# Keys of an attention block split once and spread by DMAs over even and odd rows, with normalising on VectorE and a new order of the work

## Chip, cores and metric

The kernel runs on all 8 cores of one Trainium2 chip, without traffic between the cores. Its time is the device time in microseconds (us) of the slowest core. TensorE (PE) multiplies and transposes, VectorE (DVE), ScalarE (ACT) and GpSimd (POOL) work elementwise, SyncE (SP) issues most DMAs, and ScalarE can issue some too.

## What is computed

For each of 32 batch rows (128 tokens, 256 features, 16 heads of 16) the reference computes a cross attention A and a self attention block B, with a mixture of experts behind it:

```python
x = x + tanh(g_xattn[0]) * xattn(layernorm(x), ctx, ctx, mask, Wq..., Wo, bo)
# xattn: q, k, v projections; scores = q k^T / sqrt(16), masked; softmax; times v; times Wo
x = x + tanh(g_ffn[0]) * ffn(layernorm(x), ...)
# ffn: rope on q and k inputs; causal attention B with scale 1/sqrt(16); out projection;
#      u = layernorm(x + attn) * ln1_w + ln1_b; gates = softmax(u @ gate_w.T), top 2 of 8;
#      v = u + sum of the two experts' outputs times their gates; layernorm(v) * ln2_w + ln2_b
```

All inputs are float32. Products that need precision are made of split numbers: a value is held as a high part rounded to a shorter format (fp32r) and the low rest, and three products (high by high, high by low, low by high) are added.

## The kernel before

Each core has 4 batch rows, called tiles t = 0 to 3. A tile goes through attention A, then attention B, then the experts; the work of the tiles is interleaved. Nothing schedules this at run time: each engine has a program, a long list of calls such as `maxima("A", 2, 0)` (attention, tile, score bank), and it waits on semaphores inside the calls. So the order of the work is written out by hand, once per engine, and an engine that waits holds up all that stands behind it in its list.

Scores of one tile and attention fill four PSUM banks of 4 heads each. TensorE first adds the mask (`seed`), which waits until all 16 exponentials of the attention before have left the banks, and then adds the three split products (`scores`). DVE takes the row maxima of each bank (`maxima`), ACT computes the exponentials (`exponentials`, 4 per bank), TensorE transposes them (`transpose_probs`), ACT copies the transposed bank to SBUF (`probs_copy`), and TensorE multiplies with the values (`attend`). The other four banks are shared by all projections and transposes; the table WORK_USES gives each use its bank, and a use waits until the one before it in the bank was read (`take_work`, FREED_BY).

The keys of two heads share 32 partitions. So that a product meets one head alone, each key tile is stored twice, with the rows of the other head set to zero. Before, three engines did that: DVE added the bias and multiplied with `head_mask` (`keys`, twice the size), ACT rounded the result to the high part (`keys_high`, 128x512), and POOL subtracted to get the low part (`keys_low`, 128x512).

POOL also normalises x and y (`normalise`, used by `apply_x` and `apply_y`), and computes the root in `inverse_root`, the first two of the four quarter sums of the softmax (`sum_quarters`), the masks and the low parts of the expert weights (`expert_low`). SP issues all large loads one behind the other at the start, the experts' weights (`load_experts(0)`, `load_experts(1)`, 1 MB each) as the last of them. ACT rounds these weights in eight pieces: `expert_high(0)` is the first, and it waits for the whole first load (`ld_e0`).

## Time and profile before

| what | value |
|---|---|
| median of 3 runs | 124.82 us (124.65 to 124.91) |
| the profiled execution | 124.75 us |
| its span on the slowest core | 123.0 us |
| busy: PE, DVE, ACT, POOL | 106.5, 87.9, 79.5, 88.1 us |

The span runs from the first to the last instruction of the slowest core; 1.75 us of the execution's time lie around it. Busy time of PE is that of its matmuls, whose ends are modelled and overlap with the next one's start. An engine's rows give the start, the busy time, the instruction and, in brackets, the idle time before it with what ended it.

### The profile page before, as it was taken

The page shows a single profiled execution, that of the slowest core. Times are in us where ns is not written, and L with a number is a line of the kernel's source. Part 1 is how long each engine was busy: PE and PEld are TensorE (multiplying, and loading weights), DVE is VectorE, ACT ScalarE, POOL GpSimd, SP SyncE. Part 2 cuts the span into 40 slices and gives each one's busy share as a digit, 9 for nine tenths or more (in the row PEclk, how much of TensorE's full clock was granted, in tenths as well). Part 3 has the DMA queues.
Part 4 walks back from the last instruction along what each step waited for, and adds up shares of the span by engine and source line. Part 5 has one row for each costly group of instructions (what it writes and reads, how often), then busy time and mean ns, then how long its engine had stood idle before and what let it go on. Part 6 is the DMA issues. An engine that isn't in the chain of part 4 may idle for free.

```text
span 123.0 us, 3162 instructions; the slowest of 8 cores (121.9 to 123.0 us)
## 1 busy us (share of the span) xinstructions
PE 106.5 (87%) x1086; PEld 81.7 (66%) x1086; DVE 87.9 (71%) x233; ACT 79.5 (65%) x295; POOL 88.1 (72%) x148
## 2 busy tenths in 40 slices
PE   7978995899659989997989989999999999999700
PEld 2546993787449757785769758867867787778500
DVE  6135995365456685857596779958998998998863
ACT  2132898799929999899999979999983200120000
POOL 6357998999799899999999799999994802031020
PEclk9999999999999999999999999999999999999995
DMA  3799999992000000000000000000000010001101
GB/s 100 189 250 280 225 217 255 339 312 93 0 11 0 0 0 5 0 0 3 5 0 0 5 0 0 0 5 0 0 5 5 0 38 5 0 0 48 43 0 43
DMA packets 4207, 7.63 MB, mean 62 GB/s; under 512 B 728, under 2 KB 2400, under 8 KB 3936
## 3 DMA queue, kind: packets, MB, share of 16 engines
q1 hardware_dynamic: 3760, 7.23, 21.1%
q10 hardware_dynamic: 432, 0.20, 0.7%
q8 instruction: 9, 0.15, 0.5%
q14 instruction: 6, 0.05, 0.1%
HBM read 6.91 MB, written 0.52 MB: 60 GB/s over the span
## 4 chain that ended last, share of the span: by engine, by line
POOL 38%; DVE 23%; PE 15%; issue 10%; DMA 6%; ACT 3%; SPq 2%; POOLq 1%; DVEq 0%
DVE scratch L1015 11%; POOL normed L1212 7%; PE bank L287 6%; DMA x_in<-in_x 6%; POOL inv_sums L1315 5%; POOL k_lo L1307 4%; POOL scratch L1296 3%; POOL scratch L1317 3%; POOL base L1281 2%; PE bank L294 2%; ACT probs L683 2%; PE bank L411 2%; POOL inv_sums L1323 2%; POOL rstd_B L1208 2%; PE bank L299 2%
## 5 line engine op out<-in xcount | busy, mean ns | idle before, releaser
L693 ACT ACTIVATE probs_t<-bank 128x512 f32<-128x512 f32 x32 | 19.9, 671 | 2.4 <-PE bank L411 2.4
L683 ACT ACTIVATE probs<-bank,neg_max_A 128x128 f32<-128x128 f32 x64 | 20.6, 422 | 0.4 <-DVE neg_max_A L931 0.3
L683 ACT ACTIVATE probs<-bank,neg_max_B 128x128 f32<-128x128 f32 x64 | 20.6, 413 | 0.2 <-DVE neg_max_B L931 0.2
L411 PE MATMUL bank<-ident,probs 128*128 128x128 f32 x128 | 19.1, 278 | 1.0 <-ACT probs L683 0.6
L411 PEld LDWEIGHTS bank<-ident,probs 128*128 128x128 f32 x128 | 14.1, 140 | 4.5 <-issue 2.6
L1015 DVE SCALAR_TENSOR_TENSOR scratch<-bank,gates,scratch 128x256 f32<-128x256 f32 x32 | 15.3, 479 | 2.0 <-issue 0.3
L294 PE MATMUL bank<-w_experts_hi,u_hi 128*128 128x512 f32 x32 | 14.1, 439 | 0.1
L931 DVE TENSOR_REDUCE neg_max_B<-bank 128x4 f32<-128x512 f32 x16 | 10.3, 680 | 4.3 <-PE bank L402 4.3
L294 PE MATMUL bank<-w_experts_hi,u_lo 128*128 128x512 f32 x32 | 12.7, 396 | 0.0
L294 PE MATMUL bank<-w_experts_lo,u_hi 128*128 128x512 f32 x32 | 12.6, 395 | 0.0
L1315 POOL TENSOR_TENSOR inv_sums<-probs 128x256 f32<-128x256 f32 x16 | 11.8, 739 | 0.6
L931 DVE TENSOR_REDUCE neg_max_A<-bank 128x4 f32<-128x512 f32 x16 | 10.2, 679 | 1.3 <-PE bank L402 1.3
L1206 POOL TENSOR_SCALAR var_eps<-mean_var 128x1 f32<-128x1 f32 x8 | 1.5, 192 | 13.2 <-DVE mean_var L856 12.9
L1307 POOL TENSOR_TENSOR k_lo<-scratch,k_hi 128x512 fp32r<-128x512 f32 x8 | 10.4, 1294 | 0.4 <-ACT k_hi L672 0.2
L1265 POOL TENSOR_TENSOR w_experts_lo<-w_experts_f,w_experts_hi 128x512 fp32r<-128x512 f32 x8 | 10.2, 1285 | 0.1
L926 DVE SCALAR_TENSOR_TENSOR scratch<-bank,cols,head_mask 128x256 f32<-128x256 f32 x16 | 7.0, 476 | 4.6 <-POOL head_mask L1224 2.9
L430 PE MATMUL bank<-probs_t,values 128*32 128x128 f32 x256 | 10.1, 278 | 0.0
L683 ACT ACTIVATION_READ_ACCUMULATOR probs<-bank,neg_max_A 128x1 f32 x32 | 8.9, 279 | 0.0
L683 ACT ACTIVATION_READ_ACCUMULATOR probs<-bank,neg_max_B 128x1 f32 x32 | 8.8, 275 | 0.0
L1317 POOL TENSOR_TENSOR scratch<-inv_sums 128x128 f32<-128x128 f32 x16 | 7.5, 468 | 1.3
L430 PEld LDWEIGHTS bank<-probs_t,values 128*32 128x32 f32 x256 | 6.1, 109 | 2.5 <-issue 1.9
L672 ACT ACTIVATE k_hi<-scratch 128x512 fp32r<-128x512 f32 x8 | 5.6, 697 | 2.8 <-DVE scratch L926 2.8
(125 smaller groups left out, 270.3 us busy)
## 6 DMA issues: line engine op xcount, KB each, us to landing
w_experts_f<-in_experts SPq DMA_DIRECT2D x2, 1024.0 KB, 16.0
rows_B<-in_rows_B SPq DMA_DIRECT2D x1, 772.0 KB, 12.1
x_in<-in_x SPq DMA_DIRECT2D x4, 128.0 KB, 7.2
out<-x_in SPq DMA_DIRECT2D x4, 128.0 KB, 1.7
ctx_t<-in_ctxT SPq DMA_DIRECT2D x3, 128.0 KB, 7.4
rows_A<-in_rows_A SPq DMA_DIRECT2D x1, 257.0 KB, 7.6
w_Ak<-in_Ak SPq DMA_DIRECT2D x1, 256.0 KB, 3.2
w_Aq<-in_Aq SPq DMA_DIRECT2D x1, 256.0 KB, 6.6
```

What stands on the lines that cost most here:

```text
L294: done = pe.matmul(out_ap, l, r, start=n == 0, stop=n == len(terms) - 1)
L411: done = pe.transpose(bank[:, i * P:(i + 1) * P], probs[prob_slot(tag, t)][:, b * GROUP + i, :], ident[:])
L430: done = pe.matmul(bank[strip:strip + STRIP, c * P:(c + 1) * P], values[t][:, head_of(b, i), :], probs_t[prob_slot(tag, t)][:, b * GROUP + ...
L683: done = act.activation(probs[prob_slot(tag, t)][:, n, :], score_banks[b][:, i * P:(i + 1) * P], ACT.Exp, bias=neg_max[tag][t][:, n:n + 1] ...
L693: act.activation(probs_t[prob_slot(tag, t)][:, b * GROUP:(b + 1) * GROUP, :].rearrange("p h q -> p (h q)"), work_bank(f"{tag}_pt{b}", t)[: ...
L931: dve.tensor_reduce(neg_max[tag][t][:, b * GROUP:(b + 1) * GROUP], score_banks[b][:].rearrange("p (h k) -> p h k", k=P), AXIS_X, ALU.max, ...
L1015: dve.scalar_tensor_tensor(out=moe[t][e % 2], in0=work_bank(f"pair{e // 2}", t)[:, (e % 2) * EMBED:(e % 2 + 1) * EMBED], scalar=gates[t][: ...
L1212: pool.tensor_scalar(normed[t][:], src[t][:], mean_var[n][t][:, 0:1], rstd[n][t][:], ALU.subtract, ALU.mult).then_inc(sem[signal], 1)
L1265: pool.tensor_tensor(experts_lo[:, :, cut], experts_f[stage][:, :, at * EMBED:(at + 1) * EMBED], experts_hi[:, :, cut].bitcast(F32), ALU.s ...
L1307: pool.tensor_tensor(k_lo[t][:], k_heads[t], k_hi[t][:].bitcast(F32), ALU.subtract).then_inc(sem[tag + "_kl"], 1)
L1315: pool.tensor_tensor(half_sums[t], exps[:, :, 0:P // 2], exps[:, :, P // 2:P], ALU.add).then_inc(sem[tag + "_half"], 1)
L1317: pool.tensor_tensor(quarter_sums[t][:, b * GROUP:(b + 1) * GROUP, :], half_sums[t][:, :, 0:P // 4], half_sums[t][:, :, P // 4:P // 2], AL ...
```

## The change

1. Keys. ACT now reads the projected keys from PSUM and adds the bias while it rounds (`keys_high`, two 128x128 halves), DVE makes the low part from the same bank (`keys_low`, two halves), and both lie compactly in `scratch`. Two DMAs of 64 rows each (`spread_keys`) then copy the even rows into one half of `k_masked` and the odd rows into the other; the rest of `k_masked` was set to zero once by DVE (`zero_masked`, 128x1024 per tile). The columns of the projections are interleaved by head for that, and the scale goes into the copies of x and of the roped tile. ACT issues the DMAs of tiles A 0 and A 1, SP those of the other six. `head_mask`, the DVE `keys` and the POOL `keys_low` are gone.
2. `normalise` moves from POOL to DVE.
3. All orders and WORK_USES are new. On SP the loads of the experts stand behind `spread_keys("A", 3)`. On TensorE all 18 warm-up matmuls stand at the start, ahead of `A_k(0)`.
4. `scores` waits for the DMAs (`A_km0` and so on, 32 each) instead of for the split.

```diff
-        k_hi, k_lo = (per_tile(f"k_{part}", [P, CHUNKS, 2, P], F32R) for part in ("hi", "lo"))
+        k_masked = per_tile("k_masked", [P, 2, 2, CHUNKS, P], F32R)
+        k_hi, k_lo = ([a[:, :, part] for a in k_masked] for part in range(2))
...
+            def spread_keys(tag, t):
+
+                sp.wait_ge(sem[tag + "_kl"], CHUNKS * (t + 1))
+                if tag == "A":
+                    sp.wait_ge(sem["c_masked"], t + 1)
+                for odd in range(2):
+                    sp.dma_start(k_masked[t][odd:P:2, odd].bitcast(F32), keys[t][odd:P:2].bitcast(F32)).then_inc(sem[f"{tag}_km{t}"], 16)
...
+            spread_keys("A", 2)
+            spread_keys("A", 3)
+            load_experts(0)
+            load_experts(1)
+            spread_keys("B", 0)
...
-                    pe.wait_ge(sem[tag + "_kh"], t + 1)
-                    pe.wait_ge(sem[tag + "_kl"], t + 1)
+                    pe.wait_ge(sem[f"{tag}_km{t}"], 32)
...
             def keys_high(tag, t):
-                act.wait_ge(sem[tag + "_kf"], CHUNKS * (t + 1))
-                act.activation(k_hi[t][:], k_heads[t], ACT.Copy).then_inc(sem[tag + "_kh"], 1)
+                act.wait_ge(sem[tag + "_k_mm"], t + 1)
+                if t == 0:
+                    act.wait_ge(sem["c_cols"], 2)
+                for c in range(CHUNKS):
+                    act.activation(keys[t][:, 0, c, :], work_bank(tag + "_k", t)[:, c * P:(c + 1) * P], ACT.Identity,
+                                   bias=k_col[tag][:, c:c + 1]).then_inc(sem[tag + "_kh"], 1)
...
+            def keys_low(tag, t):
+
+                dve.wait_ge(sem[tag + "_kh"], CHUNKS * (t + 1))
                 for c in range(CHUNKS):
+                    dve.scalar_tensor_tensor(out=keys[t][:, 1, c, :], in0=work_bank(tag + "_k", t)[:, c * P:(c + 1) * P],
+                                             scalar=k_col[tag][:, c:c + 1], in1=keys[t][:, 0, c, :].bitcast(F32), op0=ALU.add,
+                                             op1=ALU.subtract).then_inc(sem[tag + "_kl"], 1)
...
+            zero_masked(0)
+            bf16_constants()
+            zero_masked(1)
+            zero_masked(2)
             zero_values()
             stats_x(0)
+            zero_masked(3)
+            apply_x(0)
+            keys_low("A", 0)
...
-            apply_x(0)
-            head_columns()
```

On ACT, the first rounding of expert weights (w_experts_hi) stood behind the exponentials of A 2, the high keys of B 0 (k_hi) and three copies of transposed probabilities (probs_t). In the kernel before:

```order
L672 ACTIVATE k_hi<-scratch 128x512
L646 ACTIVATE normed_t<-bank 128x256
L693 ACTIVATE probs_t<-bank 128x512 x3
L683 ACTIVATE probs<-bank,neg_max_A 128x128 x8
L646 ACTIVATE o_t<-bank 128x256
L698 ACTIVATE inv_sums<-bank 128x256
L683 ACTIVATE probs,sums_A<-bank,neg_max_A 128x128 x8
L672 ACTIVATE k_hi<-scratch 128x512
L693 ACTIVATE probs_t<-bank 128x512
L667 ACTIVATE q_hi<-bank,cols 128x128 x4
L693 ACTIVATE probs_t<-bank 128x512 x2
L717 ACTIVATE w_experts_hi<-w_experts_f 128x2x256
```

The same stretch after the change, from the last exponentials of A 1 and the high keys of A 3 (now written to scratch) on:

```order
L708 ACTIVATE probs,sums_A<-bank,neg_max_A 128x128 x4
L688 ACTIVATE scratch<-bank,cols 128x128 x2
L718 ACTIVATE probs_t<-bank 128x512 x2
L742 ACTIVATE w_experts_hi<-w_experts_f 128x2x256
L723 ACTIVATE inv_sums<-bank 128x256
L718 ACTIVATE probs_t<-bank 128x512
L659 ACTIVATE o_t<-bank 128x256
L708 ACTIVATE probs<-bank,neg_max_A 128x128 x8
L688 ACTIVATE scratch<-bank,cols 128x128 x2
L680 ACTIVATE q_hi<-bank,cols 128x128 x2
L708 ACTIVATE probs,sums_A<-bank,neg_max_A 128x128 x8
```

The first `expert_high` now stands two copies behind the high keys of A 3, ahead of all exponentials of A 2.

On SP, what is issued behind the weights of B, in the kernel after the change (w_experts_f are the two loads of the experts):

```order
L224 DMA w_Bo<-in_Bo 128x512
L271 DMA gate_f<-in_gate_w 128x16
L246 DMA k_masked<-scratch 64x512 [waits s_c_masked,s_A_kl]
L246 DMA k_masked<-scratch 64x512
L246 DMA k_masked<-scratch 64x512 [waits s_c_masked,s_A_kl]
L246 DMA k_masked<-scratch 64x512
L238 DMA w_experts_f<-in_experts 128x2048 x2
L246 DMA k_masked<-scratch 64x512 [waits s_B_kl]
```

The experts' loads, which waited for nothing that is computed, now stand behind two waits for low keys of DVE, those of tiles A 2 and A 3.

On DVE, the head of the program up to the first low keys. Before:

```order
L1030 MEMSET values 128x512 x4
L854 BN_STATS stats_A<-x_in 128x6
L856 BN_AGGR mean_var_A<-stats_A 128x2
L926 SCALAR_TENSOR_TENSOR scratch<-bank,cols,head_mask 128x256 x2
L1026 CAST ident_bf<-ident 128x128
```

After:

```order
L1069 MEMSET k_masked 128x1024
L1062 CAST ident_bf<-ident 128x128
L1069 MEMSET k_masked 128x1024 x2
L1066 MEMSET values 128x512 x4
L881 BN_STATS stats_A<-x_in 128x6
L883 BN_AGGR mean_var_A<-stats_A 128x2
L1069 MEMSET k_masked 128x1024
L899 TENSOR_SCALAR normed<-x_in,mean_var_A,rstd_A 128x256
L961 SCALAR_TENSOR_TENSOR scratch<-bank,cols,scratch 128x128 x2
```

Three zeroings of 128x1024 now stand ahead of the first statistics, a fourth behind them, and the normalising behind that.

## Rows read from the trace of the kernel before

**Rows 1.** The page: busy time of PE, and the chain that ended last by engine.
```profile
PE 106.5 (87%) x1086; PEld 81.7 (66%) x1086; DVE 87.9 (71%) x233; ACT 79.5 (65%) x295; POOL 88.1 (72%) x148
POOL 38%; DVE 23%; PE 15%; issue 10%; DMA 6%; ACT 3%; SPq 2%; POOLq 1%; DVEq 0%
```

**Rows 2.** Stretches: length, busy us of PE, PEld, DVE, ACT, POOL, clock, DMA.
```profile
13.00:40.00 27.00, 22.60 (x270) 18.63 (x268) 16.88 (x43) 22.95 (x95) 24.43 (x38) 1.00 0.57 158
...
40.24:91.10 50.86, 47.94 (x590) 37.22 (x581) 38.71 (x99) 48.80 (x181) 47.28 (x70) 1.00 0.01 2
41.76:116.20 74.44, 71.36 (x706) 55.55 (x706) 60.31 (x165) 51.28 (x190) 53.52 (x85) 1.00 0.02 5
```

**Rows 3.** Groups of instructions: POOL's work on keys and its normalising of y.
```profile
L1307 POOL TENSOR_TENSOR k_lo<-scratch,k_hi 128x512 fp32r<-128x512 f32 x8 | 10.4, 1294 | 0.4 <-ACT k_hi L672 0.2
...
L1212 POOL TENSOR_SCALAR normed<-x,mean_var_B,rstd_B 128x256 f32<-128x256 f32 x4 | 4.9, 1228 | 0.2
```

**Rows 4.** Timelines of DVE and PE in the first 12 us.
```profile
0.97 2.11 DVE L1030 MEMSET values<- 128x512 f32 x4 [0.97 <-PEq L1498]
4.05 0.43 DVE L854 BATCH_NORM_STATS2 stats_A<-x_in 128x6 f32<-128x256 f32 x1 [0.97 <-DMA x_in<-in_x]
...
0.83 4.03 PE L308 MATMUL bank<-const-bfloat16-1.0 128*128 128x512 bf16 x11 [0.83 <-PEq L1498]
...
11.55 0.39 PE L402 MATMUL bank<-k_hi,q_hi 32*128 32x256 f32 x4
```

**Rows 5.** DMA: issues (KB, us to landing); queues in 4:8 us; packets in 8:12.
```profile
out<-x_in SPq DMA_DIRECT2D x4, 128.0 KB, 1.7
...
mask_u<-in_mask ACTq DMA_DIRECT2D x1, 64.0 KB, 6.8
...
q1 hardware_dynamic: 509, 0.71, 70.7%
q10 hardware_dynamic: 143, 0.07, 8.0%
...
DMA packets 880, 1.12 MB, mean 279 GB/s; under 512 B 98, under 2 KB 574, under 8 KB 880
```

**Rows 6.** An issue on ACT's queue, and the stretch in which only experts' weights move.
```profile
1.71 0.45 ACTq L726 DMA_DIRECT2D mask_u<-in_mask  x1
...
25.00:27.00 2.00, 2.00 (x18) 1.60 (x11) 1.40 (x4) 2.00 (x12) 2.00 (x2) 1.00 1.00 344
```

**Rows 7.** ACT: its timeline at three places, and its busy time in two stretches.
```profile
13.28 1.14 ACT L683 ACTIVATE probs<-bank,neg_max_A 128x128 f32<-128x128 f32 x4 [0.26 <-DVE neg_max_A L931]
...
29.10 0.79 ACT L672 ACTIVATE k_hi<-scratch 128x512 fp32r<-128x512 f32 x1
...
36.25 0.38 ACT L646 ACTIVATE o_t<-bank 128x256 f32<-128x256 f32 x1 [2.56 <-PE bank L299]
...
13.28:29.62 16.34, 15.11 (x63) 1.00 0.91 252
29.62:40.24 10.62, 8.06 (x33) 1.00 0.02 7
```

**Rows 8.** PE: queries of A 3, the first scores of B 0, its last two matmuls.
```profile
36.05 1.06 PE L287 MATMUL bank<-normed_t,w_Aq 128*128 128x128 f32 x8
...
41.76 0.39 PE L402 MATMUL bank<-k_hi,q_hi 32*128 32x256 f32 x4 [0.15 <-DVE q_lo L915]
...
115.56 0.40 PE L294 MATMUL bank<-w_experts_lo,u_hi 128*128 128x512 f32 x1
115.80 0.39 PE L294 MATMUL bank<-w_experts_hi,u_lo 128*128 128x512 f32 x1
```

**Rows 9.** The tail: DVE's last operations, and the clock while PE is idle.
```profile
115.45 2.83 DVE L1015 SCALAR_TENSOR_TENSOR scratch<-bank,gates,scratch 128x256 f32<-128x256 f32 x5
...
119.91 0.48 DVE L886 SCALAR_TENSOR_TENSOR normed<-scratch,mean_var,rows_B 128x256 f32<-128x256 f32 x1 [0.95 <-POOL rstd L1208]
...
120.00:121.00 1.00, 0.00 (x0) 0.00 (x0) 0.88 (x2) 0.00 (x0) 0.00 (x0) 0.50 0.00 0
```

More of the change, by code:

```diff
@@ L27 @@
 SCALE = HEAD_DIM ** -0.5
+ROOT_SCALE = SCALE ** 0.5
 EPS = 1e-5
@@ L539, in tensor_program @@
             scores("A", 3, 1)
-            transpose_probs("B", 0, 3)
+            B_rope_t(1)
+            attend("A", 2, 3)
+            transpose_probs("B", 0, 2)
+            B_k(1)
+            project_o("A", 2)
+            transpose_probs("A", 3, 0)
+            B_v(0)
+            B_q(1)
+            B_v(1)
+            transpose_probs("A", 3, 1)
+            transpose_probs("B", 0, 3)
+            transpose_probs("A", 3, 2)
+            B_y_t(2)
+            seed("B", 1)
+            scores("B", 1, 0)
+            scores("B", 1, 1)
+            B_rope_t(2)
+            transpose_probs("A", 3, 3)
             inverse_t("B", 0)
-            B_y_t(1)
-            B_q(1)
-            B_k(1)
+            attend("A", 3, 0)
+            attend("A", 3, 1)
+            attend("A", 3, 2)
             attend("B", 0, 0)
@@ L789, in scalar_program @@
-            exponentials("A", 3, 3)
-            expert_high(1)
-            probs_copy("A", 3, 0)
-            probs_copy("A", 3, 1)
+            keys_high("B", 1)
+            exponentials("A", 3, 1)
+            probs_copy("A", 3, 0)
+            exponentials("A", 3, 2)
+            queries("B", 1)
+            exponentials("A", 3, 3)
+            probs_copy("A", 3, 1)
+            y_copy(2)
+            probs_copy("A", 3, 2)
+            probs_copy("B", 0, 3)
+            expert_high(2)
             rope_copy(2)
-            probs_copy("A", 3, 2)
@@ L1088, in vector_program @@
+            maxima("A", 3, 2)
+            finish_a(2)
+            stats_y(2)
+            keys_low("B", 1)
+            maxima("A", 3, 3)
+            apply_y(2)
+            add_values("B", 0)
+            add_values("B", 1)
             rope_even(2)
             queries_low("B", 1)
+            maxima("B", 1, 0)
+            inverse_sums("A", 3)
+            maxima("B", 1, 1)
+            maxima("B", 1, 2)
             divide("B", 0)
-            maxima("A", 3, 3)
+            maxima("B", 1, 3)
@@ L1119, in vector_program @@
             stats_u(1)
+            gate_logits(0)
+            maxima("B", 2, 3)
+            keys_low("B", 3)
+            apply_u(1)
+            queries_low("B", 3)
             add_values("B", 3)
-            keys("B", 3)
             inverse_sums("B", 2)
-            apply_u(1)
-            bias_sum(0)
-            queries_low("B", 3)
+            gate_rank(0)
+            gate_choice(0)
             maxima("B", 3, 0)
             maxima("B", 3, 1)
+            divide("B", 2)
             maxima("B", 3, 2)
-            divide("B", 2)
+            bias_sum(0)
@@ L1180, in vector_program @@
             expert_sum(7, 2)
+            apply_v(1)
+            stats_v(2)
             bias_sum(3)
-            stats_v(2)
             expert_sum(0, 3)
@@ L1185, in vector_program @@
             expert_sum(2, 3)
-            apply_v(2)
             expert_sum(3, 3)
@@ L1192, in vector_program @@
             stats_v(3)
+            apply_v(2)
             apply_v(3)
@@ L1484 @@
     table = constants()
-    arrays["cols"] = np.stack([c[by_head].reshape(CHUNKS, P).T for c in columns] + [table["head_rows"]], axis=1)
+    arrays["cols"] = np.stack([c[by_head].reshape(CHUNKS, P).T for c in columns], axis=1)
     arrays["rope"] = np.stack([table["rope_cos"], table["rope_sin"]], axis=1)
```

591 lines of the change are left out of this document (273 added, 318 removed), and 3 rows, old and new, of the table WORK_USES.

## The prediction

> **What bounds the kernel now.** I read the page first. The chain that ended last runs through POOL for 38% of the span, and POOL is busy for 88.1 us [rows 1]; between 13 and 40 us it works 24.43 of 27.00 [rows 2]. So taking work off POOL looks right: its low keys cost 1.29 us each, its normalising 1.23 us each [rows 3], 16 operations of some 20 us together. But the chain names only who came last. The stretches show how much waiting there is to be won. From 41.76 to 116.20 us PE works 71.36 of 74.44, so it idles 3.1 us in all; from 40.24 to 91.10 us ACT works 48.80 of 50.86 and idles 2.1 [rows 2]. Only before 40 us is there more: PE and ACT idle 4.4 and 4.1 us of 27.00 [rows 2], the longest piece 2.56 us on ACT, where the roped tile 0 came late from POOL [rows 7]. PE and ACT are both nearly full; a stall of either that is longer than these reserves can't be made good. The tail is PE and DVE side by side: PE's last matmul starts at 115.80 [rows 8], DVE follows with its sums until 118.3, waits 0.95 us for a root, applies it and stores [rows 9].
>
> **The part on POOL and DVE.** POOL loses 20 us, and nothing new comes to it but a small scaling. DVE loses the doubled keys and gets the low keys and the normalising, each operation no longer than the 0.43 us of a 128x256 pass in the timeline [rows 4]; it is busy 38.71 of 50.86 us in the middle [rows 2], so I take this as hidden, and it costs up to half a microsecond per tile where a maximum stands behind it. ACT's two halves cost what its one pass over 512 columns did (taken as equal). What POOL's relief is worth is at most the idle time above.
>
> **The head.** Four zeroings of 128x512 took 2.11 us, 0.53 each [rows 4]; twice the size is 1.06. DVE starts at 0.97, does three of them and the cast (3.3 us) and the four old ones (2.1): it gets to the statistics of x at 6.45 instead of 4.05 [rows 4]. The root (0.95 from the last statistics [rows 9]) is hidden under the fourth zeroing, which ends at 8.1; normalising is done at 8.55, TensorE's transposes and ACT's copy at 9.5. PE meanwhile runs all 18 warm-ups (eleven took 4.03 us [rows 4], the other seven 0.24 each like the last 512-column matmuls [rows 8], 1.7) and starts the keys at 6.5; their high and low parts are ready by 9.1, under the same cover. ACT issues the two DMAs at 9.5 and 9.95 (0.45 each [rows 6]). When do they land? Before, no such transfer existed. Lower bound: 1.7 us, a store of 128 KB with the queues empty [rows 5], so 11.65. Upper bound: 6.8 us, what the 64 KB mask on ACT's own queue took while SP's loads ran [rows 5], so 16.75. The head is the crowded time: while that mask moved, ACT's queue (q10) got 143 packets against 509 of SP's (q1), 1 to 3.6 [rows 5]. The two DMAs are 128 rows of 2 KB, 8 for each of 16 engines; with 29 of SP's between them that is 37 x 16 x 2 KB = 1.2 MB, at 279 GB/s [rows 5] 4.2 us, plus 1.2 us fixed (1.7 less 0.5 for its own bytes): 9.5 + 5.4 = 14.9. I take 14.9, because the mask's row is nearest in queue and time.
>
> The Trainium skill (DMA: Bandwidth & Descriptors, Queues, rings and completion order) says that each DMA engine goes round between the rings that have work. If that meant packet for packet, 16 x 16 x 2 KB at 279 GB/s would give 12.6 us instead of 14.9, and the sum below would be 2.3 us lower.
>
> So the first scores start at 14.9 instead of 11.55 [rows 4], and the first exponentials, 1.73 us later as before [rows 4, 7], at 16.63 instead of 13.28. Keys of A 2 are by then rounded already. From 13.28 to 29.62, where the high keys of A 3 (started at 29.10 [rows 7]) give way to the next copy, ACT works 15.11 us [rows 7], and the new order has the same operations there less the 0.52 of keys A 2. With no idle time at all, the high keys of A 3 end at 16.63 + 15.11 - 0.52 = 31.2, 1.6 late. Here POOL's relief is already spent.
>
> **The experts' load.** This is the wait I expect to decide. In the new order of ACT only two copies (1.0 us) stand between the high keys of A 3 and the first rounding of expert weights, which needs a 1 MB load. SP may not issue that load until it has issued the spreading of A 3, which waits for DVE's low keys of A 3. Counted from the end of the high keys: low keys 0.7 (two operations like the low queries, and the semaphore), two issues 0.95, then the load 1.2 fixed plus 1.05 MB at 344 GB/s [rows 6] 3.05: it lands 5.9 us after, and ACT waits 5.9 - 0.96 = 4.95 us. No transfer of 1 MB at any rate of these rows makes that less than 4. All of ACT's list is behind it: the inverse sums and last copy of A 1, the roped copy of B 0, the exponentials of A 2. PE gets as far as `attend("A", 1, 2)` and stops; DVE stops at the maxima of A 2 since the banks stay full. The old 2.56 us wait for the roped tile [rows 7] disappears inside it.
>
> **Sum at the first scores of B 0.** ACT's work from 29.62 to 40.24 was 8.06 us [rows 7]; now two roundings of 0.5 are added and a copy of 0.27 is left for later: 8.8. The exponentials of A 2 end at 31.2 + 4.95 + 8.8 = 44.95, the mask takes 0.4, the scores of B 0 start at 45.35 instead of 41.76 [rows 8]. By then PE has also left two projections of A 3 undone that it had done before, 0.9 each (a row of eight such matmuls reads 1.06 with its modelled end [rows 8]). PE is 3.6 + 1.8 = 5.4 us behind, ACT 1.6 + 4.95 - 2.56 = 4.0.
>
> **To the end.** PE has 3.1 us of idle time behind that point [rows 2]. A better order and a faster POOL win back between none and all of it; I take half, 1.5. At the very end `apply_v(2)` (two passes, 0.95 us) moves from before the last sums into the 0.95 us wait for the last root [rows 9]: 0.95 won. Span 123.0 + 5.4 - 1.5 - 0.95 = 125.95. The same by ACT is 4.0 - 1.0 - 0.95 = +2.05; the later of the two counts, and I keep PE's. With the 1.75 us around the span: **127.7 us**, 2.9 over the profiled execution of 124.75, which is 0.07 below the median. Spreading in the B tiles I cost at nothing: 3.5 us of PE work or the end of the exponentials lies between the keys of B 0 and their scores, and 5 and more for the others, against 0.5 + 0.7 + 0.95 + 1.7 = 3.85 us for high, low, issues and landing. If that cover is short it is 0.3 us for B 0 alone.
>
> **Rivals.**
> 1. TensorE falls to its lower clock in the stall. It idles from about 34 to 38.5 us; before, its last matmul started at 115.80, nothing came behind it, and the granted clock was 0.50 (1.2 GHz) by 120 [rows 8, 9]. The first eleven warm-ups of 512 columns took 0.37 us each [rows 4], the last matmuls of that width 0.24 [rows 8]. Projections and transposes of 3.4 us would then run at half pace, some 1.5 us more: 129.2.
> The Trainium skill (TensorE: Matmul & The Clock Gate, Rules for kernel authors) warns of this: an idle gap of this kind between bursts puts the array back to half clock; the trace's tail agrees with 0.50.
> 2. The other side, faster: the experts' load is no wait. For that its first piece would have to be there when ACT asks, at 32.2, which it isn't unless the low keys of A 3 are made some 4 us before their place in ACT's order allows, or ACT reaches the rounding 5 us late for another reason that would have cost the same before. Then PE is 5.4 - 4.95 = 0.45 behind, and with 1.5 and 0.95 won the time is 122.8. It decides if the wait is under about 2 us.
> 3. POOL's relief wins back all 3.1 us, and the head's transfer lands at its lower bound, 3.25 earlier: 127.7 - 1.6 - 3.25 = 122.9, faster although both waits are there; one of the two alone gives 124.5 or 126.1.
> 4. The relief wins nothing (129.2), and the head lands at 16.75 (+1.85): 131.0.
>
> **How the numbers follow.** The forecast, both waits and no more, 126.2 to 129.2: 0.48. Rival 1, or part of rival 4, 129.2 to 131: 0.17. Partial gains, 125.1 to 126.2: 0.14. About no change: 0.05. Rivals 2 and 3 with others on the faster side: 0.16. 0.2% (0.25 us) is about what a measurement of this kernel can tell from none. Faster 0.16, same 0.05, slower 0.79. Range 124.3 to 130.8.
>
> **What would show it.** An ACT row of w_experts_hi near 37 us with 4 to 6 us idle before it, ended by the DMA of w_experts_f; PE idle from about 34; first scores at 14 to 16 us with PE waiting for a DMA of k_masked; POOL busy for some 68 us, and its share of the chain gone. The prediction is wrong if that ACT row has no wait, if the first scores start before 12.5, or if PE's idle time behind 45 us is still 3 us or more.

## The result, and the profile after

The changed kernel takes 141.66 us (141.23 to 141.96), the kernel before 124.86 beside it: 1.1331 times as long, with a 95% interval of 1.1278 to 1.1384. The forecast was 127.7 with a range of 124.3 to 130.8. The direction was right, the size was not: 16.8 us instead of 2.9. Every ratio here and below leaves out executions in which one half of the chip ran disturbed or that were over 1.5% above the fastest of their kernel, so it is not always the quotient of the two medians. The profiled core has a span of 139.4 us; the eight cores lie between 134.3 and 139.4, against 121.9 to 123.0 before.

The page first: busy times, then the granted clock in 40 slices, then the chain by engine, which answer to [rows 1].
```profile
PE 110.9 (80%) x1086; PEld 86.3 (62%) x1086; DVE 92.8 (67%) x245; ACT 79.7 (57%) x303; POOL 68.9 (49%) x133
...
PEclk9999955599998556999999999999999999999995
...
PE 53%; DVE 16%; ACT 9%; issue 8%; DMA 8%; POOL 2%; POOLq 1%; ACTq 0%; DVEq 0%
```
POOL has indeed lost 19 us and nearly all of its share of the chain (2% instead of 38), and PE has the same 1,086 matmuls, but PE is busy for 4.4 us more and idle for 12 us more. The clock row says why the first: at two places of the span it was granted half of full speed. The costliest groups of the page name the waits that go with those places (busy, mean ns, idle before and what ended it; then KB and us from issue to landing):
```profile
L415 PE MATMUL bank<-k_masked,q_hi 32*128 32x256 f32 x128 | 7.5, 321 | 8.5 <-DMA k_masked<-scratch 8.5
...
L742 ACT ACTIVATE w_experts_hi<-w_experts_f 128x512 fp32r<-128x512 f32 x8 | 5.5, 687 | 7.7 <-DMA w_experts_f<-in_experts 7.7
...
w_experts_f<-in_experts SPq DMA_DIRECT2D x2, 1024.0 KB, 7.1
k_masked<-scratch SPq DMA_DIRECT2D x12, 128.0 KB, 2.1
...
k_masked<-scratch ACTq DMA_DIRECT2D x4, 128.0 KB, 7.7
```
Both are the waits that the forecast named, each longer than it said. The spreading of the B tiles and of A 2 and A 3 lands in 2.1 us at the median and makes PE wait nowhere.

**The head.** The timeline of the DMA issues (start, duration) and of PE:
```profile
10.02 1.88 SPq L224 DMA_DIRECT2D w_Bk<-in_Bk  x1
10.03 1.96 ACTq L697 DMA_DIRECT2D k_masked<-scratch  x2
```
```profile
21.73 0.80 PE L415 MATMUL bank<-k_masked,q_hi 32*128 32x256 f32 x8 [8.48 <-DMA k_masked<-scratch]
```
The issue at 10.03 is 0.5 us later than forecast. The two issues took 1.96 us together (0.52 and 1.42) instead of 0.45 each [rows 6], and SP's single issue beside them took 1.88. From then on, what the queues moved, in 12 to 14 and in 14 to 16 us (q1 is SP's, q10 ACT's; packets, MB, share of the time):
```profile
q1 hardware_dynamic: 268, 0.37, 81.4%
q10 hardware_dynamic: 2, 0.00, 0.5%
...
q1 hardware_dynamic: 266, 0.38, 71.5%
q10 hardware_dynamic: 62, 0.11, 13.9%
```
In [rows 5] ACT's queue had got 143 packets to SP's 509; here it got 2 to 268, and then 62 to 266. This is core 6, the slowest; from 12 to 14 us ACT's queue moved 0 to 46 packets on the other seven, and their first scores started between 18.0 and 21.2 us. All eight are later than 16.75, the forecast's upper bound.

**The experts' load.** ACT, SP's issues and PE, in order of time:
```profile
39.24 0.75 ACT L688 ACTIVATE scratch<-bank,cols 128x128 fp32r<-128x128 f32 x2
...
48.71 0.63 ACT L742 ACTIVATE w_experts_hi<-w_experts_f 128x512 fp32r<-128x512 f32 x1 [7.74 <-DMA w_experts_f<-in_experts]
```
```profile
41.39 1.10 SPq L246 DMA_DIRECT2D k_masked<-scratch  x2
42.54 1.52 SPq L238 DMA_DIRECT2D w_experts_f<-in_experts  x2
```
```profile
49.71 1.94 PE L443 MATMUL bank<-probs_t,values 128*32 128x128 f32 x32 [7.13 <-issue]
...
58.90 0.51 PE L415 MATMUL bank<-k_masked,q_hi 32*128 32x256 f32 x8
```
The high keys of A 3 end at 39.99, the experts' load is issued at 42.54, ACT goes on at 48.71 and PE at 49.71. The first scores of B 0 start at 58.90 instead of 41.76 [rows 8], 17.1 us late. The spans differ by 16.4, so the whole loss lies before 59 us. From the first scores of B 0 to the end of the span all cores of the kernel before take 81.2 us, those of the changed kernel 80.5: 0.7 us is won there. The same stretch as in [rows 2], up to PE's last matmul:
```profile
58.90:132.60 73.70, 71.30 (x734) 57.32 (x718) 60.30 (x168) 51.47 (x196) 42.41 (x73) 1.00 0.05 16
```
PE has the same work in it (71.30, before 71.36) and idles 2.4 us instead of 3.1.

**The clock.** The stretches (length; busy us of PE, PEld, DVE, ACT, POOL; clock; DMA):
```profile
14.00:16.00 2.00, 0.00 (x0) 0.00 (x0) 1.24 (x5) 0.00 (x0) 1.48 (x4) 1.00 0.85 244
...
18.00:26.00 8.00, 4.27 (x31) 3.53 (x32) 2.59 (x6) 1.28 (x5) 0.65 (x1) 0.50 0.57 212
...
45.00:53.00 8.00, 3.29 (x38) 2.94 (x39) 1.02 (x2) 3.72 (x12) 2.71 (x4) 0.50 0.64 256
...
55.00:130.00 75.00, 71.68 (x741) 57.42 (x740) 60.81 (x170) 55.30 (x214) 43.47 (x77) 1.00 0.06 19
```
PE stops at 13.25 and at 42.6; each time the granted clock is 0.50 (1.2 GHz) some microseconds into the stall and still is when work comes back (in 18 to 26 and 45 to 53 us).

**The tail** has the wait for the last root reduced from 0.95 us [rows 9] to 0.44, with the two moved operations ahead of it:
```profile
136.28 0.48 DVE L924 SCALAR_TENSOR_TENSOR normed<-scratch,mean_var,rows_B 128x256 f32<-128x256 f32 x1 [0.44 <-POOL rstd L1259]
```
The end comes no sooner for it: PE's last matmul starts at 132.20 (before 115.80 [rows 8]), and from there to the end of the span both kernels take 7.2 us.

### The profile page after: what moved, and what is told of

Its sections match the earlier page's. It is cut to its first block, busy times and chain, and to the rows that moved or that the text cites. A ratio compares the mean times of both kernels' runs of the same rounds, so it can differ in the third digit from the quotient of the medians.

```text
span 139.4 us, 3188 instructions; the slowest of 8 cores (134.3 to 139.4 us)
## 1 busy us (share of the span) xinstructions
PE 110.9 (80%) x1086; PEld 86.3 (62%) x1086; DVE 92.8 (67%) x245; ACT 79.7 (57%) x303; POOL 68.9 (49%) x133
## 3 DMA queue, kind: packets, MB, share of 16 engines
q1 hardware_dynamic: 4720, 8.81, 20.7%
## 4 chain that ended last, share of the span: by engine, by line
PE 53%; DVE 16%; ACT 9%; issue 8%; DMA 8%; POOL 2%; POOLq 1%; ACTq 0%; DVEq 0%
PE bank L301 16%; PE bank L308 10%; DMA k_masked<-scratch 8%; DVE scratch L1051 6%; PE bank L443 6%; ACT probs L708 5%; PE bank L424 5%; PE bank L322 5%; PE bank L415 4%; PE bank L313 4%; ACT probs_t L718 1%; PE bank L401 1%; ACT q_hi L680 1%; DVE neg_max_B L967 1%; DVE stats L881 1%
## 5 line engine op out<-in xcount | busy, mean ns | idle before, releaser
L708 ACT ACTIVATE probs<-bank,neg_max_B 128x128 f32<-128x128 f32 x64 | 20.7, 413 | 0.0
L424 PE MATMUL bank<-ident,probs 128*128 128x128 f32 x128 | 18.3, 276 | 0.2
L415 PE MATMUL bank<-k_masked,q_hi 32*128 32x256 f32 x128 | 7.5, 321 | 8.5 <-DMA k_masked<-scratch 8.5
L308 PE MATMUL bank<-w_experts_hi,u_lo 128*128 128x512 f32 x32 | 12.6, 395 | 0.0
L443 PEld LDWEIGHTS bank<-probs_t,values 128*32 128x32 f32 x256 | 7.1, 116 | 9.0 <-issue 8.5
L415 PEld LDWEIGHTS bank<-k_masked,q_hi 32*128 32x128 f32 x128 | 5.4, 200 | 10.3 <-DMA k_masked<-scratch 8.7
L992 DVE TENSOR_TENSOR o_t<-bank,inv_sums 128x256 f32<-128x256 f32 x8 | 3.4, 423 | 10.1 <-PE bank L443 9.8
L742 ACT ACTIVATE w_experts_hi<-w_experts_f 128x512 fp32r<-128x512 f32 x8 | 5.5, 687 | 7.7 <-DMA w_experts_f<-in_experts 7.7
```

Source lines behind the costliest of these rows:

```text
L308: done = pe.matmul(out_ap, l, r, start=n == 0, stop=n == len(terms) - 1)
L415: done = pe.matmul(score_banks[b][:, c * 2 * P:(c + 1) * 2 * P], queries[t][strip, c, :], heads[t][strip, :, c, :], start=False, stop=True ...
L424: done = pe.transpose(bank[:, i * P:(i + 1) * P], probs[prob_slot(tag, t)][:, b * GROUP + i, :], ident[:])
L443: done = pe.matmul(bank[strip:strip + STRIP, c * P:(c + 1) * P], values[t][:, head_of(b, i), :], probs_t[prob_slot(tag, t)][:, b * GROUP + ...
L708: done = act.activation(probs[prob_slot(tag, t)][:, n, :], score_banks[b][:, i * P:(i + 1) * P], ACT.Exp, bias=neg_max[tag][t][:, n:n + 1] ...
```

## The experiments

Ratios are to the kernel before on the same chip, with 95% intervals. "Changed" is the kernel after.

### 1. Hold the later loads until A 0's spreading has landed
```
+            sp.wait_ge(sem["A_km0"], 32)
             load_weight("Ao")
```


> SP holds back its loads from w_Ao on until the keys of tile A 0 are spread; nothing else differs from the changed kernel. Theory (the spreading of A 0 is slow because SP's loads fill the same DMA engines): the two DMAs land within 2 to 3.5 us of their issue at 10, the first scores start at 12.5 to 14 us instead of 21.7, TensorE's clock stays at 1.00 there, and the time falls by 7 to 10 us, to 132 to 135. Rival (ACT's queue or the copy of every second row is slow by itself): first scores at 19 us or later, time within 2 us of 141.7. Either way the later loads arrive some 3 us later.

134.59 us, 1.0807 (1.0752 to 1.0862): 7.1 us less than the changed kernel. The two DMAs landed in 3.1 us, and PE's first scores started 7.02 us earlier:
```profile
11.56 3.22 PE L302 MATMUL bank<-ctx_t,w_Ak 128*128 128x128 f32 x16
14.71 0.51 PE L416 MATMUL bank<-k_masked,q_hi 32*128 32x256 f32 x8
```
So the loads issued on SP beside and behind them, and not the spreading by itself, made the head late. The clock did not stay at 1.00 there: it was 0.61 from 11.5 to 14.71, and PE came to the scores only when the keys of A 1 and A 2 were projected, 1.7 us after the landing. At the end 7.1 us are won by the medians, 6.5 by the ratios. The experts' wait grew from 7.74 to 8.87, and 0.9 us less passed between the first scores and its start, so the lateness came through, but not by itself.

### 2. Load the experts' weights before the spreading of A 2 and A 3
```
+            load_experts(0)
+            load_experts(1)
             spread_keys("A", 2)
             spread_keys("A", 3)
-            load_experts(0)
-            load_experts(1)
```


> The experts' loads are issued before the spreading of A 2 and A 3, as early as in the kernel before. Theory (ACT's 7.7 us wait comes from the load standing behind the low keys of A 3): the wait is gone or under 1 us, TensorE's clock stays at 1.00 around 45 us, and the time falls by 6 to 9 us, to 133 to 136. Rival (the two megabytes only move the trouble: the spreading of A 0, A 1 or A 2 gets later behind them, or another wait of the same length was hidden in this one): less than 4 us won.

131.29 us, 1.054 (1.046 to 1.062): 10.4 us less. The experts' wait is gone from the list of waits. PE's first scores were still late:
```profile
20.80 0.80 PE L415 MATMUL bank<-k_masked,q_hi 32*128 32x256 f32 x8 [5.95 <-DMA k_masked<-scratch]
```
Theory, and by more than it said (133 to 136). By the profiled executions the gain is the wait of 7.74, 0.93 by which the first scores came earlier, and 2.0 more between the first scores and those of B 0. Most of that, 1.7 us, lies behind the high keys of A 3, where the clock was 1.00 here and 0.50 from 45 to 53 us in the changed kernel. I put it down to the restart at the lower clock, without having it apart.

### 3. Ask for the experts' weights later
```
             probs_copy("A", 1, 2)
-            expert_high(0)
...
+            expert_high(0)
             gate_high()
```
(POOL's `expert_low(0)` moved behind it likewise.)


> The loads stay behind the spreading of A 3; instead the first rounding of expert weights on ACT stands 4 places later, behind the copy of the first transposed bank of A 2, and its low part on POOL behind the quarter sums of A 2. Theory: the same wait as in the run with the early loads is gone, and the time is within 1.5 us of that one's, 133 to 136. Rival (a load that ends near 49 us meets the exponentials of A 2 again): ACT waits 2 us or more at the new place.

137.82 us, 1.1031 (1.0967 to 1.1096): 3.8 us less only, outside what the theory gave (133 to 136). The wait moved rather than went, and to another place than the rival's:
```profile
54.10 0.80 PE L415 MATMUL bank<-k_masked,q_hi 32*128 32x256 f32 x8 [6.24 <-DMA k_masked<-scratch]
```
```profile
56.42 0.81 ACT L659 ACTIVATE normed_t<-bank 128x256 f32<-128x256 f32 x2 [6.45 <-PE bank L313]
```
With ACT free to run ahead, the keys of B 0 were ready while the 2 MB were still on their way, and their spreading stood behind them on SP's queue. It's the same load, paid for by another.

### 4. Keep PE busy through the first stall
```
-            seed("A", 0)
             A_k(1)
             A_k(2)
+            warm_up(34)
+            seed("A", 0)
```


> 34 more warm-up matmuls (7 us) on TensorE ahead of the mask of A 0, while it waits for the keys of A 0; they write banks that the mask overwrites. Theory (the fall of the clock costs something of its own): the scores, values and queries of A 0 and A 1 run at 1.00 instead of 0.50, the first exponentials start 0.5 to 1 us sooner after the keys land, and the time falls by 1 to 2 us, to about 140. Rival (ACT sets the pace there and the clock costs nothing): less than 0.5 us.

141.27 us, 1.1315 (1.1244 to 1.1387): no change that the intervals can tell. The clock did what was wanted until the second stall. On core 6, the slowest, it fell again behind that:
```profile
8.00:40.00 32.00, 28.57 (x298) 20.00 (x297) 17.63 (x47) 18.59 (x74) 16.78 (x35) 1.00 0.45 137
...
55.00:60.00 5.00, 4.14 (x56) 3.42 (x51) 2.63 (x5) 3.46 (x11) 3.02 (x7) 0.70 0.01 2
...
65.00:70.00 5.00, 4.68 (x62) 3.90 (x63) 2.84 (x6) 4.11 (x12) 3.13 (x4) 0.72 0.00 0
```
The first exponentials started 1.73 us after the first scores instead of 2.41. Up to the first scores of B 0 more is gained: from the first scores to there, without the experts' wait, the eight cores take 26.9 to 28.2 us (median 27.7), those of the changed kernel 28.4 to 29.8 (29.2). So the first drop costs about 1.5 us. Two things hide it. The 34 matmuls run until 19.7 or later, so that no core starts its scores before 19.98, where the changed kernel's start from 18.0 on; and core 6 takes 83.3 us from the first scores of B 0 to its end, with the clock at 0.70 in places, where the other seven take 80.5 to 80.6. The number at the end says that these warm-ups don't pay, not that the drop is free.

### 5. Both: hold, and load the experts early
The edits of experiments 1 and 2 together.


> Both repairs of the load order together: SP holds its loads from w_Ao on until the keys of A 0 are spread, and the experts' loads come before the spreading of A 2 and A 3. Theory (two separate waits, whose costs add: 7.1 us by the first, 10.4 by the second run): 141.7 - 17.5 = 124.2, between 123 and 126.5, both waits below 1 us, clock near 1.00 throughout. Rival (the new order and the spreading cost more besides, or the held loads now come too late for their users): 127 or more.

129.07 us (127.75 to 129.59), 1.0349 (1.0288 to 1.041): a miss, inside the rival's range (127 or more). The two gains, 7.1 and 10.4, should have made 17.5; 12.6 came (by the ratios 6.5 and 9.9, and 12.2). PE, the landing of A 2's two transfers, and the clock behind:
```profile
35.52 0.80 PE L416 MATMUL bank<-k_masked,q_hi 32*128 32x256 f32 x8 [4.57 <-DMA k_masked<-scratch]
```
```profile
DMA to landing us min/median/max: 12.3/13.2/14.0
```
```profile
36.00:38.00 2.00, 2.00 (x28) 1.78 (x25) 0.80 (x2) 0.18 (x1) 0.00 (x0) 0.50 0.01 3
```
Nearly all of the missing 5 us is here. The head had become punctual, so the keys of A 2 were ready at 20.7, and their two transfers of 128 KB stood on SP's queue behind weights and 2 MB of experts' weights. The stall had moved once more.

### 6. On top of that, shorten the head
Statistics of x behind two zeroings of keys instead of three and the values', the zeroing of the values and the last one of keys behind the low keys of A 0. The spreading of A 0 waits for its own zeroing alone, and the warm-ups are spread out as before:
```
             zero_masked(1)
+            stats_x(0)
             zero_masked(2)
-            zero_values()
-            stats_x(0)
-            zero_masked(3)
             apply_x(0)
             keys_low("A", 0)
+            zero_masked(3)
+            zero_values()
```


> As the run with both repairs, and the head put back: the warm-ups are spread among the first keys and transposes as in the kernel before, and of the zeroings only three stand ahead of the normalising of x 0 (one of values and one of k_masked come behind the low keys of A 0). Theory: the keys of A 0 are split near 7.5 instead of 9.3 us, the first scores start 1.5 to 2 us sooner, and the time falls by 1 to 2 us below that run. Rival (the two DMAs then meet the early loads that can't be held, and land no sooner): less than 0.5 us.

128.76 us, 1.0332 (1.0296 to 1.0368): the rival. On the slowest cores the first scores started 0.6 us earlier (13.7 instead of 14.3), and 0.3 us at the end is within the intervals. Its two DMAs were issued at 7.7, 1.2 us earlier than in experiment 5, but took 4.9 to 5.4 us to land instead of 3.5 to 4.8. PE waited 4.3 us for A 2's spreading all the same.

### 7. Only the normalising, in the kernel before
```
             stats_x(0)
+            apply_x(0)
             keys("A", 0)
```
(and so on for eight tiles, each taken from POOL and put on DVE near its first use; nothing of the rest of the change.)


> The kernel before with one part of the change alone: normalising of x and y on VectorE instead of GpSimd, each placed on VectorE shortly ahead of its first user; keys, loads and all other orders as before. It takes 9.8 us off GpSimd, which the chain of before names for 38%. Theory (TensorE and ScalarE are nearly full, so it is worth at most their idle time): 0.5 to 2.5 us faster, 122.3 to 124.3. Rival (GpSimd was not what held the others, or VectorE's added passes delay maxima): within 0.3 us of before or slower.

120.33 us, 0.9664 (0.9633 to 0.9695): faster than the kernel before by 4.2 us, more than the 0.5 to 2.5 that I gave it. PE, and its busy time from 13 to 40 us (22.60 in [rows 2]):
```profile
10.70 0.39 PE L402 MATMUL bank<-k_hi,q_hi 32*128 32x256 f32 x4
```
```profile
13.00:40.00 27.00, 23.94 (x306) 1.00 0.55 154
```
The first scores start 0.85 us sooner than in [rows 4], and PE gets 1.3 us more work done before 40. From the first scores of B 0 to the end the eight cores take 79.6 to 79.7 us instead of 81.2, so 1.6 of the 4.2 us are won behind it.

### 8. Hold, then A 2's spreading, then the experts
```
+            sp.wait_ge(sem["A_km0"], 32)
             load_weight("Ao")
...
             spread_keys("A", 2)
-            spread_keys("A", 3)
             load_experts(0)
             load_experts(1)
+            spread_keys("A", 3)
```


> SyncE holds its later loads until A0's spreading has landed, as in the run that held and loaded early, and issues the spreading of A2 ahead of the experts' two loads, that of A3 behind them. The run that held and loaded early took 129.1 us: in it A2's spreading, issued at 20.7, landed 12.3 to 14.0 us later behind 2 MB of experts' weights, TensorE waited 4.6 us for it, and its clock was 0.50 from 36 to 40. Theory (what is left of the loss is this queueing and the clock drop that follows it): both gone, A2 lands by 26, no wait of TensorE over 1 us after the first scores, 123 to 125 us. Rival 1 (the experts now land too late, or A3's spreading takes A2's place behind them): a wait of 3 us or more moves to ScalarE's first reading of them or to A3's scores, 127 us or more. Rival 2 (the new order itself is slower): no such wait, clock near 1.00 throughout, and still 127 or more.

124.44 us, 0.9907 (0.9867 to 0.9947): the change with SP's list alone put in another order is 0.9% faster than the kernel before. By the ratios 17.8 us lie between this kernel and the changed one, where experiments 1 and 2 had won 6.5 and 9.9; the 1.4 between is no more than their intervals leave open. The time is as told (123 to 125), but A 2's spreading landed later than 26, and two cores waited over 1 us. The cores differ. The profiled execution took 125.58 us, the longest of seven (123.10 to 125.58), with cores from 120.1 to 123.8; in the one that took 124.44 they lie between 120.0 and 122.7. Cores 6 (span 123.8) and 7 (span 120.5):
```profile
20.00:24.00 4.00, 2.29 (x46) 1.83 (x49) 0.58 (x2) 3.10 (x12) 3.29 (x8) 1.00 0.97 222
24.00:28.00 4.00, 3.38 (x55) 2.38 (x47) 2.48 (x5) 2.95 (x11) 1.41 (x3) 0.61 0.98 352
28.00:32.00 4.00, 4.00 (x12) 3.32 (x13) 2.26 (x7) 2.65 (x14) 1.82 (x4) 0.54 0.83 270
```
```profile
20.00:24.00 4.00, 3.86 (x70) 3.20 (x74) 1.94 (x6) 3.95 (x16) 3.24 (x8) 1.00 0.75 213
24.00:28.00 4.00, 3.38 (x45) 2.39 (x33) 3.46 (x9) 4.00 (x18) 3.15 (x6) 1.00 0.96 342
```
On core 6 the spreading of A 1 landed up to 9.0 us after its issue, on core 7 up to 5.3. The first waits 1.7 us for it and loses its clock, the second doesn't, and they end 3.3 us apart. Core 2 (span 123.3) waited 1.9 us for the same. Core 3 (span 123.5) did not: its transfers landed within 5.2 us, and PE stood still at another place, for nothing that the profile names, and lost its clock there (0.90 and 0.67 in 24 to 28 and 28 to 32 us):
```profile
27.95 1.86 PE L302 MATMUL bank<-w_Ao,o_t 128*128 128x256 f32 x4 [2.93 <-issue]
```

### 9. The same with normalising back on GpSimd
```
             inverse_root("A", 0)
+            apply_x(0)
```
(eight times, and the eight calls taken off VectorE.)


> The same, with the eight normalisations on GpSimd again, each right behind its inverse root. Theory 1 (moving them to VectorE is worth the same in this order as in the order before, where it alone gave 4.2 us): 3 to 5 us slower than the run beside it. Theory 2 (it is worth what it is only while GpSimd is full; the keys split once has already taken about 10 us off GpSimd, so the second relief buys little): at most 1.5 us slower.

129.32 us, 1.0344 (1.0304 to 1.0384), 4.4% above experiment 8, or 5.4 us, a little more than the 3 to 5 of theory 1. The groups of that kernel have the eight on POOL at 1.22 us each, where the changed kernel has them on DVE at 0.53 and 0.50:
```profile
L1313 POOL TENSOR_SCALAR normed<-x_in,mean_var_A,rstd_A 128x256 f32<-128x256 f32 x4 | 4.9, 1226 | 0.4
```
```profile
L899 DVE TENSOR_SCALAR normed<-x_in,mean_var_A,rstd_A 128x256 f32<-128x256 f32 x4 | 2.1, 534 | 0.0
```
Theory 2 falls: with the eight operations on it POOL is at 78.5 us here, 10 less than in the kernel before, and yet the move is worth as much. So what it wins is not room on a full POOL alone. About half lies behind the first scores of B 0 (82.8 to 83.1 us from there to the end on the eight cores, 80.5 to 80.8 in experiment 8). The normalised tile comes 0.7 us sooner each time, and in the kernel before PE waited for it in three places:
```profile
PE bank L299 <- POOL normed L1212: 1.7, 3, 1.1
```
In experiment 7 it waits for it nowhere. That the shorter operation and not its place in the lists makes the gain is argued from these rows; no run holds the one and moves the other.

### 10. Experiment 7, with the last normalisation but one behind the last statistics
```
-            apply_v(2)
...
             stats_v(3)
+            apply_v(2)
             apply_v(3)
```


> The kernel before with normalising on VectorE alone (120.3 us), and in addition the last normalisation but one moved behind the last statistics, where VectorE stood idle for 0.94 us. Theory (the end of that kernel is bound by VectorE): its 0.96 us of work disappears from the path, 119.2 to 119.8 us. Rival (the last sums of the experts end with TensorE's products, and VectorE had slack there): no change, 120.2 to 120.5.

121.89 us, 0.9766 (0.974 to 0.9791). Not faster, and above the rival's range too. DVE's last root wait and the landing of the stores, in this kernel on core 6 and then in experiment 7 on core 7:
```profile
115.85 0.48 DVE L897 SCALAR_TENSOR_TENSOR normed<-scratch,mean_var,rows_B 128x256 f32<-128x256 f32 x1 [0.44 <-POOL rstd L1227]
```
```profile
DMA to landing us min/median/max: 1.7/1.7/3.0
```
```profile
115.76 0.48 DVE L897 SCALAR_TENSOR_TENSOR normed<-scratch,mean_var,rows_B 128x256 f32<-128x256 f32 x1 [0.94 <-POOL rstd L1227]
```
The idle time went from 0.94 to 0.44, and the last normalisation started where it had. On three of eight cores (1, 4 and 6) the last store then took 2.2 to 3.4 us to land instead of 1.7 to 1.9, issued 1.4 us behind the one before it instead of 5.4. On core 6, the slowest, that is 1.3 of the 1.4 us by which its span is longer than the slowest of experiment 7. That the two stores hinder one another is argued from this alone.

### 11. Loads in the order of need, with two holds
```
+            sp.wait_ge(sem["A_km0"], 32)
             load_weight("Ao")
             sp.dma_start(rope[:], dram["rope"]).then_inc(sem["ld_rope"], 16)
+            sp.wait_ge(sem["A_km1"], 32)
+            load_experts(0)
             load_weight("Bk")
             load_weight("Bq")
+            spread_keys("A", 2)
...
```


> SyncE's loads in the order in which they are needed and never ahead of a spreading that is due first: hold until A0's spreading has landed, then the weights Ao and the rotation, hold until A1's has landed, then experts' first half, Bk, Bq, the spreading of A2, rows_B, Bv, Bo, the gate, the experts' second half, the spreading of A3. In the run with one hold and the experts behind A2's spreading (124.4 us; cores from 120.1 to 123.8) A1's spreading landed up to 9.0 us after its issue and A2's up to 10.1 us, and the three cores on which TensorE's clock fell were 123.3 to 123.8, four of those on which it stayed at 1.00 were 120.1 to 120.5. Theory (only those late landings are left): A1's within 3 us, A2's within 6 us, the clock at 1.00 up to 60 us on all cores, and 121 to 122.5 us. Rival 1 (the 4.3 MB now start too late): waits for w_experts_f, rope or w_Bk of 2 us or more, 124 or more. Rival 2 (landings were not what separated the cores): they land sooner and the time stays at 123.8 to 124.8.

123.22 us, 0.9906 (0.9876 to 0.9937): the same as experiment 8, between the theory's range and that of rival 2. A 1's spreading landed in 3.6 us at most on every core, and PE waited for neither A 1's nor A 2's. The rest did not come as told: A 2's took 6.3 to 8.3 us, and on five cores the clock was 0.72 from 10 to 16 us. The first scores started at 14.6 to 14.8 on seven cores, where seven of experiment 8 have 13.2 to 13.7; core 7 alone was at 13.15. So this run doesn't settle what punctual landings are worth. The profiled execution took 127.33 us, the longest of eleven, with cores from 120.3 to 125.5; in the one of 123.22 they lie between 119.8 and 121.4. On core 2, the slowest, PE stood still ahead of the output projection of A 0:
```profile
28.65 1.44 PE L303 MATMUL bank<-w_Ao,o_t 128*128 128x256 f32 x3 [2.69 <-issue]
```
Its weight load had run at 26.6, and its weights had landed long before. What held it back isn't named by the profile. In the half microsecond that began at 26.0 one packet of 0.02 MB moved on an instruction queue (q8). On cores 1 and 6, which stood still in the same way, it moved in the half microsecond from 25.5 on and the matmul came at 28.89 and 28.12; on core 0 it moved in the one from 24.0 on and the matmul waited only 0.77 us, for VectorE. Core 3 of experiment 8 stood still at the same matmul, with its packet between 25 and 26. So it looks as though instructions had been late behind the loads. That is argued from five cores and was not tested, and it bears on the long executions, not on the median.

### 12. Experiment 7 again


> The kernel before with normalising on VectorE alone, unchanged from the run that gave 120.3 us and 0.9664 of before, once more on the chip of this call. The run with the last but one normalisation moved behind the last statistics came to 0.9766 on another call. Theory 1 (the move costs, by the last two stores running into one another): again 0.964 to 0.969. Theory 2 (the difference is between calls): 0.973 to 0.979.

120.71 us, 0.9694 (0.9663 to 0.9726), against 0.9766 for experiment 10: the intervals don't touch, so the moved normalisation costs 0.7 to 1.0% and is no gain. It's theory 1, with the ratio just above the edge that I had set. This kernel, the normalising alone, is the fastest of all: 0.9664 and 0.9694 on two chips.

## Why the prediction was wrong, step by step

**The direction and the two places were right.** The chain of cause was as told: a late transfer at the head, then a load of 1 MB that SP issues too late, both on the path that sets the end. Experiments 1, 2 and 8 remove them, and the whole loss with them.

**Where the sum went wrong.** The first scores of B 0 were forecast at 45.35 and came at 58.90, 13.55 us later. Of that 6.83 is the landing at the head, 2.79 the experts' wait, 1.96 the stretch between the first scores and the end of the high keys of A 3 (18.26 instead of 16.3) and 1.97 ACT's and PE's work behind those keys without the wait (11.17 instead of 9.2). Behind B 0's scores the sum gave 0.65 won, and 0.7 was. That agreement is luck: of its three terms, 1.8 for projections left undone measured nothing (PE has 71.30 us there, before 71.36), the 1.5 for less idle time 0.7, and the 0.95 of the tail nothing.

**First failed step: the landing at 14.9, "because the mask's row is nearest in queue and time".** The first scores started at 21.73, and outside my upper bound of 16.75 as well. The mask's DMA in [rows 5] was issued at 1.71 [rows 6], when SP had issued three loads. By 10 us SP had issued eleven more, and its next issue took 1.88 us; ACT's queue then got 2 packets to 268, not 1 to 3.6. I had taken a queue's share from transfers that were issued ahead of most of the other queue's. Its packets were of half a kilobyte, too (143 for 0.07 MB), so that by bytes it had got 1 to 10. Experiment 1 shows the counterfactual: with SP's loads from w_Ao on held back the two DMAs land in 3.1 us, not in the 5.4 of the forecast. That the first scores then start at 14.71, next to 14.9, is luck: PE was busy with other keys until then. Mis-sized by 6.8 us.

The Trainium skill (DMA: Bandwidth & Descriptors, Queues, rings and completion order) says that an engine goes round between rings with work at packet granularity, a packet there being a group of descriptors. I had weighed even turns, by the profile's packets, for a landing 2.3 us earlier. 268 packets to 2, while both queues had work issued, are not even turns. Why ACT's queue got so little is open.

**Second: the experts' wait of 4.95 us was 7.74.** The chain had the right links. Issue came 2.55 us after the high keys of A 3 instead of 1.65, because DVE had an inverse sum and a rope pass ahead of the low keys, and because an issue took 0.55 us; and the first half landed 6.1 us after its issue instead of 4.25. 0.9 and 1.9 us make up the difference. The rate of 344 GB/s in [rows 6] was that of a queue already running. Here the load was issued at 42.54, and what moved was 133 GB/s in the microsecond from 43, then:
```profile
44.00:45.00 1.00, 0.00 (x0) 0.00 (x0) 0.00 (x0) 0.00 (x0) 0.00 (x0) 0.65 0.36 63
45.00:46.00 1.00, 0.00 (x0) 0.00 (x0) 0.00 (x0) 0.00 (x0) 0.00 (x0) 0.50 0.67 213
46.00:47.00 1.00, 0.00 (x0) 0.00 (x0) 0.00 (x0) 0.00 (x0) 0.00 (x0) 0.50 1.06 426
```
The full rate came 3.5 us after the issue, where the sum had 1.2 us fixed.

**Third: the clock, put at 1 in 6 and for one stall.** It fell in both, and the sum has neither. The two stretches of 1.96 and 1.97 us above are where it shows: by experiment 4 the first drop costs about 1.5 us, and in experiment 2, without the second stall, the second stretch takes 9.4 us instead of 11.2. Rival 1 had named the mechanism and a price of 1.5 us for one stall. The rest of the first stretch is the assumption that ACT has no idle time at all in it. The Trainium skill (TensorE: Matmul & The Clock Gate, Why this matters for your kernels) warns of idle gaps between bursts, and the 0.50 in 18 to 26 and 45 to 53 us agrees.

**Fourth: POOL's relief "is at most the idle time above", half of it won.** By experiments 7 and 9 the normalising on VectorE is worth 4.2 and 5.4 us, in either order. The bound held for 4.2 (PE idled 4.4 us before 40 and 3.1 behind), but I gave nothing to the part ahead of B 0's scores and 1.5 to the part behind, where the two experiments show 1.6 and 2.4 for the normalising alone. I counted POOL's busy time and PE's idle time, and not that the operation itself shortens, from 1.23 us to 0.5 on the way of every tile. The changed kernel has this gain in it, and it hid part of the loss: experiment 9, the rest of the change with no long wait for a transfer, is 3.4% slower than before.

**Fifth: the tail's 0.95 us.** Filling the wait for the last root with work that stood before the last sums assumed that those sums, and the statistics behind them, were bound by VectorE. In experiment 10 the last normalisation started no earlier (114.4 to 115.9 on the eight cores, 114.5 to 115.8 in experiment 7), and in the changed kernel the end came 7.2 us after PE's last matmul had started, as before. The term was 0, or a little below.

**Right as costed:** the B tiles' spreading at nothing (2.1 us to landing, no wait), POOL at 68 (68.9), and the first exponentials behind the scores, but for the clock.

What is still open: the 3 us between experiment 8 and experiment 7. The traces place them. From the first scores of B 0 to the end every core takes 80.5 to 80.8 us in experiment 8 and 79.6 to 79.7 in experiment 7, which is 0.9 us with no wait for a transfer in it: the new order or the spread keys are slower there by themselves, and no run parts the two. Ahead of it the four cores of experiment 8 that neither waited nor lost their clock (1, 4, 5 and 7) reach B 0 at 39.6 to 39.8, those of experiment 7 at 38.0 to 39.4. The first scores of A 0, 2.5 to 2.9 us later, are mostly made up by then. The remainder is that one core or another waits and the slowest sets the time.

## What to carry to other kernels

A small transfer that is needed at once was mis-costed here by 6.8 us, because the queues held more at its issue than in the row that priced it. Before costing one, list what has been issued and hasn't landed, and if it is megabytes, hold those loads back or issue the small one first, as experiments 1 and 8 did. When a wait is taken away, look for the next transfer on the same queue: the load that experiment 2 moved ahead made A 2's spreading late in experiment 5, and the wait of the changed kernel came back as that of experiment 3. To find where time is lost, start a stretch at the same instruction in every kernel: from the first scores of B 0 to the end it was 80.5 us in the changed kernel and in experiments 1, 2, 5 and 6, whatever had happened before. And an operation moved to an engine that does it in less than half of the time can be worth its latency on every tile, not only the room that it leaves.

## What the runs showed of the hardware that I had not expected

- With SP's loads under way, ACT's queue got 2 of 270 packets in 2 us on the slowest core and 0 to 46 on the others, and 128 KB on it took 6.1 to 11.1 us; with the later loads held back it took 3.1.
- Issuing a DMA took 0.45 us on ACT at 1.71 us [rows 6], and 0.52 and 1.42 there at 10 us with 1.88 on SP beside it.
- One normalisation of 128x256 took 1.23 us on POOL and 0.50 to 0.53 on VectorE.
- A load of 1 MB issued with little else under way on its core moved at 63 to 213 GB/s for its first microseconds and at 426 from 3.5 us on.
- The same program's transfer lands at different times on the eight cores, and the slowest sets the time: the first scores of the changed kernel started between 18.0 and 21.7 us.
